# Expert stage: three PSUM banks in turn for the tiles of the first product

## What was changed

`f1` gets a third bank. Tiles are counted through all groups (`tile = grp * FM + m`), the bank is `tile % 3`, and TensorE waits before a tile until ScalarE is done with the tile three before it. ScalarE reads the bank of the same number. Nothing else differs; the stage then holds eight PSUM tensors in place of seven.

```diff
+        F1 = 3
...
-        f1 = [a.ps(f"f1_{i}", [P, 512]) for i in range(2)]
+        f1 = [a.ps(f"f1_{i}", [P, 512]) for i in range(F1)]
...
                         for out in (hraw[:, m % HR, :], hbh[:, m, :]):
-                            last = act.activation(out, f1[m % 2][:], ACT.Gelu_apprx_tanh, bias=b1[p][:, m:m + 1])
+                            last = act.activation(out, f1[(grp * FM + m) % F1][:], ACT.Gelu_apprx_tanh, bias=b1[p][:, m:m + 1])
...
                     for m in range(FM):
-                        if m >= 2 or grp > 0:
-                            te.wait_ge(gelu_ok, grp * FM + m - 1)
+                        tile = grp * FM + m
+                        if tile >= F1:
+                            te.wait_ge(gelu_ok, tile - F1 + 1)
...
-                            last = te.matmul(f1[m % 2][:], w[:, k, m * P:(m + 1) * P], y[:, k, :],
+                            last = te.matmul(f1[tile % F1][:], w[:, k, m * P:(m + 1) * P], y[:, k, :],
                                              start=i == 0, stop=i == len(parts) - 1)
```

## The program it belongs to

```python
scores = softmax(xf @ gate_w.T)              # 16384 x 8
vals, idx = top_k(scores.T, k)               # k = 2048 tokens for each expert
y = layernorm(xf[flat_idx]) * ln_w + ln_b    # k x 8 x 256
h = einsum('knd,nfd->knf', y, fc1s) + b1s    # first product: 256 -> 1024
h = gelu(h, approximate=True)
out = einsum('knf,ndf->knd', h, fc2s) + b2s  # second product: 1024 -> 256
xf = xf.at[flat_idx].add(out * kept_w)
```

## Where the time went without the edit

| | |
|---|---|
| time, median of 3 runs | 4323.76 us (4321.89 to 4324.19) |
| the profiled execution's own time | 4334.82 us |
| its span in the trace | 4333.1 us |
| TensorE (PE) busy | 3545.1 us, 82% |
| VectorE (DVE) busy | 3741.0 us, 86% |
| ScalarE (ACT) busy | 3476.0 us, 80% |
| GpSimd (POOL) busy | 3575.5 us, 83% |
| first product, L1787, its first form on PE | 512 matmuls, mean 418 ns |
| gelu into `hraw`, L1704 on ACT | 256 activations, mean 688 ns |

### Profiler output for the unedited kernel

One profiled execution on the slowest core, in us unless ns is written; L12 is line 12 of the kernel. 1 busy time (PEld: TensorE's weight loads), 2 busy tenths in 40 slices (PEclk: granted clock), 3 DMA queues, 4 the chain that ended last, 5 costly groups with the idle time before them and its releaser, 6 DMA issues. The chain is left out here.

```text
span 4333.1 us, 57736 instructions
## 1 busy us (share of the span) xinstructions
PE 3545.1 (82%) x19574; PEld 2477.0 (57%) x19574; DVE 3741.0 (86%) x4796; ACT 3476.0 (80%) x5917; POOL 3575.5 (83%) x1883
## 2 busy tenths in 40 slices
PE   7778888888888788888888888888866399999983
PEld 3455555555555555555555555555555388888872
DVE  5899999999999999999999999999997766656655
ACT  5889999899999999999988999999883155655653
POOL 3899999999999999999999999999895266665667
PEclk9999999999999999999999999999986599999996
DMA  2667776776766677776767767666664133333346
GB/s 85 151 160 170 173 169 166 166 178 158 166 166 158 163 168 177 169 173 166 171 161 167 176 158 165 165 161 161 155 165 95 55 61 74 65 64 61 65 127 248
DMA packets 178855, 628.41 MB, mean 145 GB/s; under 512 B 33648, under 2 KB 97264, under 8 KB 119168
## 3 DMA queue, kind: packets, MB, share of 16 engines
q0 software_dynamic: 73920, 368.61, 42.3%
q1 hardware_dynamic: 104640, 256.10, 17.6%
HBM read 223.57 MB, written 68.68 MB: 67 GB/s over the span
## 5 line engine op out<-in xcount | busy, mean ns | idle before, releaser
L463 POOL TENSOR_TENSOR dbu<-du,bb 128x2048 f32<-128x2048 f32 x511 | 2429.0, 4807 | 105.3 <-DVE h L939 80.4
L939 DVE TENSOR_TENSOR_SCAN h<-da,hlast,dbu 128x512 f32<-128x512 f32 x1536 | 1867.7, 1265 | 79.1 <-POOL dbu L463 52.7
L791 PE MATMUL ht<-ident,h 128*128 128x128 f32 x8192 | 1179.6, 289 | 455.5 <-DVE h L939 167.6
L524 ACT ACTIVATE da<-dl,negA 128x512 f32<-128x512 f32 x2048 | 1413.7, 702 | 120.1 <-DVE h L939 114.6
L791 PEld LDWEIGHTS ht<-ident,h 128*128 128x128 f32 x8192 | 966.9, 147 | 868.7 <-DVE h L939 321.0
L543 ACT ACTIVATE pair<-ht,ct 128x512 f32<-128x512 f32 x896 | 592.1, 688 | 130.3 <-PE ht L791 75.0
L939 DVE TENSOR_TENSOR_SCAN h<-da,dbu 128x512 f32<-128x512 f32 x512 | 592.4, 1206 | 42.2 <-POOL dbu L463 20.1
L715 PE MATMUL spare<-xin,win 128*128 128x512 f32 x1024 | 493.5, 612 | 11.8 <-DMA xin<-in_xt 7.3
L724 PE MATMUL spare<-xh,conv 128*128 128x512 f32 x1024 | 464.0, 595 | 0.8 <-ACT xh L555 0.8
L1704 ACT ACTIVATE hraw<-f,b 128x512 f32<-128x512 f32 x256 | 176.2, 688 | 253.3 <-PE f L1787 227.8
L447 POOL DMA_DIRECT2D acc<-pair x222 | 225.1, 1014 | 143.6 <-ACT pair L543 58.3
(11 more groups left out here) (244 smaller groups left out, 5677.8 us busy)
## 6 DMA issues: line engine op xcount, KB each, us to landing
acc<-pair POOLq DMA_DIRECT2D x222, 1024.0 KB, 7.2
bb<-b_rows SPq DMA_DIRECT2D x128, 1024.0 KB, 6.4
acc<-acc POOLq DMA_DIRECT2D x64, 1024.0 KB, 7.8
dl<-du POOLq DMA_DIRECT2D x62, 512.0 KB, 5.8
x_scores<-scores_and_rows SPq DMA_DIRECT2D x33, 512.0 KB, 4.6
xin<-in_xt SPq DMA_DIRECT2D x32, 512.0 KB, 4.9
sums<-scores_and_rows SPq DMA_DIRECT2D x32, 512.0 KB, 6.3
scores_and_rows<-in_x SPq DMA_DIRECT2D x31, 512.0 KB, 3.9
```

What stands on the lines that cost most here:

```text
L463: pool.tensor_tensor(dbu[n % 2][:], du[q][:], bb[part % 2][:, m:m + 1, :].to_broadcast([P, DT, CH]), ALU.mult).then_inc(dbu_done, 1)
L524: act.activation(da[DA_SLOT[m]][:], dl[q][:, dt, :], ACT.Exp, scale=negA[:, dt, n:n + 1]).then_inc(exp_done, 1)
L791: last = te.transpose(ht[HT_SLOT[m]][:, dt * P:(dt + 1) * P], h[n % 2][:, dt, b * P:(b + 1) * P], ident[:])
L939: dve.tensor_tensor_scan(h[n % 2][:, dt, :], da[DA_SLOT[n * DT + dt]][:], dbu[n % 2][:, dt, :], start, ALU.mult, ALU.add).then_inc(scan_do ...
```

## Forecast, written ahead of the run

The prediction took TensorE to bound the expert stage, its busy figure hiding a stall on occupied banks. 27 groups x 0.69 us = 18.6 us, nothing for the last expert; 4323.8 - 18.6 gives 4305 us, range 4300 to 4311.

## Timing with the edit

Faster: a run takes 0.57% less time than it did.

| | before | after |
|---|---|---|
| time, median of 4 runs each | 4323.98 us (4321.89 to 4324.81) | 4302.18 us (4298.38 to 4304.02) |
| ratio | | 0.9943, 95% interval 0.9931 to 0.9954 |
| the profiled execution: time, span | 4334.82, 4333.1 us | 4303.73, 4302.0 us |

The kernel is faster. The medians lie 21.8 us apart; the ratio, times 4323.98, makes it 24.6 us, with an interval of 20 to 30 us. The two profiled executions differ by more, 31.1 us; the one before took longer than any run of the table. The first product of the first group starts at 3449.14 us before and at 3441.69 after, though nothing ahead of it was changed: 7.45 us of the 31.1 are not the change's. What follows is therefore measured from that first matmul on.

What follows compares the result with a forecast made beforehand.

Steps and rivals of the forecast that it cites:

- The lost time per group: First product of each group: 11.86 us against 11.17 without stalls, 0.69 us lost; over 27 groups 18.6 us won.
- ScalarE keeps up and no new wait comes: First product: ScalarE's two passes repeat every 1.40 us, level with TensorE's 1.40 us a tile; the spare bank absorbs latency.
- The clock: Expert stage, rival: without pauses the granted clock falls to 0.95 over roughly 680 us, adding 36 us, 4341 us; slower 0.03.
- The first group, counted as nothing because a low clock hides the stall: Start of the stage: one or two groups before the clock is full, slower matmuls hide the stall; 27 of 28 counted.
- The last expert, counted as no gain of its own: Last expert, sharing engines with the final normalisation: nothing counted there, but it should start and end that much earlier.

## Review

### Why the prediction had the main wait right and the size too small

**The cause.** The kernel became faster because TensorE no longer waits for ScalarE to empty the PSUM bank that it needs next. (A group is 512 tokens; there are 32, four to an expert. Its first product is eight tiles, each made by six matmuls into one bank and read by ScalarE in two passes.) With two banks, tiles on the same bank began every 3.02 us (3580.95, 3583.97, 3586.99 us). One such round, from the first matmul at 3580.95 us on, in the kernel before: the last matmul, ScalarE's second pass, the next tile's first matmul.

```profile
3582.22 0.40 PE L1787 MATMUL f<-yt_upper,w_rest 128*128 128x512 f32 x1
3583.24 0.68 ACT L1704 ACTIVATE hidden_upper<-f,b 128x512 fp32r<-128x512 f32 x1
3583.97 0.50 PE L1787 MATMUL f<-yt_upper,w_upper 128*128 128x512 f32 x1
```

It is 1.27 us to the start of the last matmul, 0.43 until ScalarE begins (3582.65), 1.27 for its two passes (to 3583.92), and 0.05 back to TensorE. Two tiles of matmuls take only 2.80 us, so each round lost 0.22 us, three times in a group: 0.67 us. With three banks the round may last 4.20 us, and it needed 3.02. The first product went from 11.87 to 11.20 us, the means over groups 1 to 27 (11.83 to 11.92 before, 11.19 to 11.21 after), and the waits of weight loads for ScalarE from 3500 to 4100 us from 40.1 us in 138 waits to none. With three banks but the old wait put back, the kernel took 4324.34 us against 4324.25 for the kernel before, with 40.3 us of those waits: it is the wait that counts, not the banks' place or their order.

**The lost time per group, forecast 0.69 us for each of 27 groups: right.** Over groups 1 to 27 TensorE needed 672.59 us before and 654.38 after, 18.21 us or 0.67 per group. The term forecast for 27 groups was 18.6 us. The reading that made it possible was the distance between starts of matmuls (0.36 us in place of 0.23 where a tile waited); TensorE's busy time said 99.99 of 100 us while it was losing 0.67 us in 25. The Trainium skill, in "Perfetto Trace Analysis", section "Matmuls", tells to rotate matmul groups through different PSUM banks so that emptying one overlaps with filling the next. The traces agree, and put a number to how far: two banks in turn still lost 0.67 us per group, because the round trip of a bank, 3.02 us, is longer than two tiles, 2.80 us.

**ScalarE keeps up and no new wait comes: right, but not because both run level.** The forecast took the 1.40 us between two tiles of ScalarE for its own pace, level with TensorE's 1.40 us a tile. It was TensorE's pace: within the steady groups, before and after, ScalarE stands idle before every tile, for 0.08 us or more. Where tiles stood ready for it, it began one every 1.14 us, as here after a pause in the first group of the changed kernel:

```profile
3450.85 0.68 ACT L1705 ACTIVATE hraw<-f,b 128x512 f32<-128x512 f32 x1
3451.99 0.70 ACT L1705 ACTIVATE hraw<-f,b 128x512 f32<-128x512 f32 x1
```

So ScalarE had 0.26 us to spare on each tile, and two banks were too few although the engine that empties them was the faster one.

**The clock: it did not fall where that was feared.** The other side put forward was a lower granted clock once the pauses are gone. It reads 1.00 from 3500 to 4100 us before and after, with 763 matmuls from 3800 to 3900 us in place of 740. It did fall where TensorE had stood idle, with either number of banks: in the last expert's third group, after a wait of 8.58 us before and 8.29 after, it reads 0.50, the 1.2 GHz level (first before, then after; the clock is the third number from the end):

```profile
4214.20:4216.90 2.70, 2.68 (x6) 2.15 (x7) 2.04 (x4) 1.11 (x2) 2.52 (x4) 0.50 1.12 428
4184.60:4187.60 3.00, 3.00 (x7) 2.42 (x8) 2.54 (x5) 2.27 (x5) 2.82 (x5) 0.50 1.03 393
```

**The first group, counted as nothing because a low clock hides the stall: wrong.** Only its first eight or so matmuls were slow (one every 0.43 us; then every 0.23), with a granted clock of 0.54 from 3449 to 3453 us and 1.00 from 3453 to 3460. That hid the wait of the third tile alone. And the group has a bigger wait that was overlooked: after the second tile ScalarE normalises the next group's rows for 2.08 us, and both banks stay full. In the kernel before:

```profile
3449.00:3453.00 4.00, 3.86 (x10) 3.07 (x11) 3.83 (x11) 0.83 (x2) 2.10 (x3) 0.54 0.51 210
3455.18 2.08 ACT L1675 ACTIVATE isin_and_xn<-xg,shift,rstd 128x256 f32<-128x256 f32 x4
```

There the TensorE row shows 1.61 us of idle time before, 0.49 after:

```profile
3458.45 0.50 PE L1787 MATMUL f<-yt_upper,w_upper 128*128 128x512 f32 x1 [1.61 <-ACT hidden_upper L1704]
```

```profile
3451.00 0.50 PE L1789 MATMUL f<-yt_upper,w_upper 128*128 128x512 f32 x1 [0.49 <-ACT hidden_upper L1705]
```

The first line is of the kernel before, the second of the changed one. A spare bank covers one more tile of TensorE's work during ScalarE's absence. The group took 29.11, 29.14 and 29.12 us with two usable banks in it (the kernel before; three banks with the old wait; three banks in the last expert alone), and 27.50 and 27.49 with three (the changed kernel; two banks in the last expert alone): 1.6 us, not zero.

**The last expert, counted as no gain of its own: wrong, and the larger miss.** The argument was that it shares its engines with the final normalisation. That is so, but TensorE still waits for ScalarE there, and what it wins is passed on whole, since 73 us follow its last matmul in every trace. From its first matmul to its last the last expert took 109.34, 108.23 and 108.37 us with two usable banks (the kernel before; three banks with the old wait; two banks in the last expert alone), and 105.18 and 105.52 us with three (the changed kernel; three banks in the last expert alone). With three banks in the last expert alone, the stage from its first matmul to the end took 880.47 us against 883.59 to 883.96 with two throughout. These are single traces; the runs' times don't show it by themselves (4324.60 us, between 4318.69 and 4329.03, against 4324.25).

Of its four groups, the first and the last won the steady 0.7 us each: 24.13 to 24.16 us with two usable banks against 23.44 with three in the first, 23.37 to 23.40 against 22.72 in the last. The two between them took 60.67 to 61.82 us together against 59.04 to 59.38, which is 1.3 to 2.8 us. In the third group ScalarE waits for GpSimd and then normalises output rows, and TensorE stops with every bank full (two lines of the kernel before, one of the changed one):

```profile
4207.02 4.04 ACT L1721 ACTIVATE scores_and_rows<-scores_and_rows,shift,rstd 128x256 f32<-128x256 f32 x8 [10.30 <-POOL shift L1602]
4214.22 0.80 PE L1787 MATMUL f<-yt_upper,w_upper 128*128 128x512 f32 x1 [8.58 <-ACT hidden_upper L1704]
4184.60 0.80 PE L1789 MATMUL f<-yt_upper,w_upper 128*128 128x512 f32 x1 [8.29 <-ACT hidden_upper L1705]
```

With two banks it stops after two tiles, with three after three; the wait itself, over 8 us, stays. How the gain of these two groups divides, and why it differs, is not settled: the second group's first product took 12.19, 12.82 and 15.11 us in the three kernels with two usable banks there.

**The sum.** From the first matmul of the stage to the end the traces give 883.96 - 860.31 = 23.65 us: 18.2 in the 27 groups, 1.6 in the first, 4.2 in the last expert, less 0.3 after it. The forecast gain was 18.6 us, 4305 us. The medians differ by 21.8 us (4302.18 us), the ratio of 0.9943 means 24.6 us (4299 us), and the lower end of the range, 4300 us, left little room for parts that had been set to zero. The direction and the wait that was removed held. The step that failed is the two terms set to zero by argument, without a look at their waits: the first group was worth 1.6 us and the last expert 4.2 in these two traces, 2.7 to 4.2 over all five.

### What to carry to other kernels

A consumer that is faster than the producer doesn't make two buffers enough: here ScalarE could take a tile every 1.14 us and TensorE made one every 1.40, yet a bank's round trip of 3.02 us was longer than two tiles, 2.80. So compare the round trip, handovers included, with the number of buffers times the producer's tile time. Look for the loss in the distance between an engine's starts and in the waits of its weight loads, as TensorE's busy time hid these short pauses. And a stage in which several engines work on other things is no reason to set a gain to zero: read there, too, what the engine waits for; ScalarE's absence in the first group made the spare bank worth more, 1.6 us against 0.67 in a steady group.

The stage now holds eight PSUM tensors. By the Trainium skill, "PSUM — Partial Sum Buffer", section "Specifications (TRN2)", a partition has eight banks, so that a fourth tile could only come from sharing another tensor's; no run here tried it, and the steady groups show no wait left that it could remove.

### What was not expected of the hardware

The start of the expert stage differed by up to 8.5 us between five executions whose code ahead of it is the same (3440.61 to 3449.14 us), while the stage as a whole repeated within 0.4 us in the two traces with the same waits (883.59 and 883.96 us; its last expert alone differed by 1.1). What varies ahead of it is not known. For a change in a late stage, times from the stage's own first matmul told 3 us apart, in one trace of each kernel, which whole runs, scattering between 4317.83 and 4330.73 us, could not.
